# Attention with its probabilities transposed by DMA instead of TensorE

**Profile.** The page is one execution under the profiler, slowest core; times in us unless marked ns, Lnnn a source line. Parts: engine busy times, 40 slices in busy tenths (PEclk is TensorE's granted clock), DMA queues, the critical chain, the costliest instruction groups (busy, mean ns, idle before and its releaser), DMA issues.

```text
span 575.4 us, 13826 instructions
## 1 busy us (share of the span) xinstructions
PE 540.7 (94%) x4624; PEld 432.7 (75%) x4624; DVE 405.7 (70%) x1155; ACT 377.6 (66%) x1050; POOL 369.5 (64%) x317
## 2 busy tenths in 40 slices
PE   4888999999999999999999999999999999999854
PEld 4766777877787887778777888788878887888643
DVE  6987574487667766677668667766677767766877
ACT  3533574478667865787678766876688658856750
POOL 0546476356757776677657865786677657874365
PEclk9999999999999999999999999999999999999998
DMA  8530020032101410131013200320023102200043
GB/s 288 175 114 0 9 53 10 10 93 61 52 14 48 112 50 9 50 101 50 18 34 115 52 18 14 101 87 18 9 91 73 37 18 59 60 20 20 1 146 147
DMA packets 16017, 35.10 MB, mean 61 GB/s; under 512 B 3376, under 2 KB 4016, under 8 KB 15856
## 3 DMA queue, kind: packets, MB, share of 16 engines
q1 hardware_dynamic: 15552, 33.70, 20.0%
q10 hardware_dynamic: 432, 1.00, 0.4%
HBM read 24.60 MB, written 2.10 MB: 46 GB/s over the span
## 4 chain that ended last, share of the span: by engine, by line
PE 79%; DVE 14%; issue 3%; ACT 3%; DMA 1%; ACTq 0%; SPq 0%
PE bank L481 19%; PE bank L430 14%; PE bank L402 12%; PE bank L490 12%; PE bank L503 9%; PE bank L446 3%; PE bank L411 3%; DVE bank L1030 2%; PE bank L387 2%; PE bank L419 2%; PE bank L351 1%; DVE probsTl L1037 1%; DVE OTl L939 1%; PE bank L467 1%; DVE Ml L933 1%
## 5 line engine op out<-in xcount | busy, mean ns | idle before, releaser
L1030 DVE CUSTOM_DVE_ANT_0 bank<-bank,mask 128x128 f32<-128x128 f32 (+3 forms) x256 | 126.9, 496 | 121.3 <-PE bank L481 119.2
L652 ACT ACTIVATE probs<-bank,nmax 128x128 f32<-128x128 f32 (+3 forms) x256 | 135.4, 529 | 95.9 <-DVE nmax L1030 95.0
L789 POOL TENSOR_TENSOR ql<-q,qh 128x512 fp32r<-128x512 f32 x64 | 82.4, 1287 | 137.1 <-ACT qh L645 137.1
L661 ACT ACTIVATE probsTh<-bank 128x128 f16<-128x128 f32 (+3 forms) x256 | 110.5, 432 | 36.4 <-PE bank L490 34.6
L1037 DVE SCALAR_TENSOR_TENSOR probsTl<-bank,probsTh 128x128 f16<-128x128 f32 (+3 forms) x256 | 124.1, 485 | 8.0 <-ACT probsTh L661 6.3
L490 PE MATMUL bank<-ident,probs 128*128 128x128 f32 x640 | 120.6, 287 | 6.0 <-DVE probsTl L1037 3.3
L503 PEld LDWEIGHTS bank<-ch,probsTh 128*128 128x128 f16 x640 | 58.1, 98 | 57.4 <-issue 40.1
L481 PE MATMUL bank<-kTh,qh 128*128 128x128 f32 (+3 forms) x256 | 101.2, 395 | 0.0
L503 PE MATMUL bank<-ch,probsTh 128*128 128x64 f16 x640 | 84.9, 196 | 0.0
L763 POOL TENSOR_TENSOR q<-q,CQ 64x512 f32<-64x512 f32 x61 | 78.1, 1281 | 9.7 <-POOL QWl L753 2.7
L503 PE MATMUL bank<-ch,probsTl 128*128 128x64 f16 x640 | 83.0, 193 | 0.0
(11 more groups left out here) (135 smaller groups left out, 1101.7 us busy)
## 6 DMA issues: line engine op xcount, KB each, us to landing
Wbuf<-in_wp SPq DMA_DIRECT2D x16, 576.0 KB, 4.0
qs<-q SPq DMA_DIRECT2D x122, 64.0 KB, 2.0
Wbuf<-in_wp SPq DMA_DIRECT2D x16, 448.0 KB, 3.6
xin<-in_x SPq DMA_DIRECT2D x8, 256.0 KB, 4.7
Wbuf<-in_x SPq DMA_DIRECT2D x1, 2048.0 KB, 9.3
out<-acc SPq DMA_DIRECT2D x8, 256.0 KB, 2.0
Wbuf<-in_wb SPq DMA_DIRECT2D x1, 1024.0 KB, 8.3
Wbuf<-in_w ACTq DMA_DIRECT2D x2, 456.0 KB, 5.2
```

Of the source, the lines that this page charges most:

```text
L652: act.activation(Pr[n % 4][:, 0:w], sBank[n % 2][:, 0:w], ACT.Exp, bias=nmax[:, n % 8:n % 8 + 1], scale=-1.0, accum_out=sums[:, (u // 2) % ...
L661: act.activation(Ph[n % 4][:, 0:w], tBank[n % 2][:, 0:w], ACT.Copy, scale=PS).then_inc(s_ph, 1)
L789: pool.tensor_tensor(ql[u % 4][:, :], q32[u % 2][:, :], qh[u % 4][:, :].bitcast(f32), ALU.subtract)\
L1030: dve.tensor_tensor_reduce(sBank[n % 2][:, 0:w], sBank[n % 2][:, 0:w], mask[:, S - w:S], 1.0, -MASKED, ALU.add, ALU.min, nmax[:, n % 8:n % ...
```

**Starting point.**

- median of 3 runs: 577.69 us (577.07 to 577.81)
- the profiled execution: 577.19 us, span of the trace 575.4 us
- TensorE matmul busy: 540.7 us (94%), 4624 instructions
- VectorE / ScalarE / GpSimd busy: 405.7 (70%) / 377.6 (66%) / 369.5 us (64%)
- chain that ended last: TensorE 79%, VectorE 14%, issue 3%, ScalarE 3%, DMA 1%
- of it, TensorE at the transposes (line 490): 12%
- DMA: 35.10 MB, mean 61 GB/s

**Computes.**

```python
q = (rms_norm(xn @ wq_a.T) @ wq_b.T)            # 32 heads of 128 + 64
kv = xn @ wkv_a.T                               # 64 latent + 64 rotary
scores = (q_nope @ k_nope.T + rope(q_pe) @ rope(k_pe).T) * scale
probs = softmax(where(causal, scores, min))     # 512 x 512 for each head and sequence
out = (probs @ v) @ wo.T
x + out * silu(base(xn) + lora(xn))
```

**Change tried.** The 128x128 transposes on TensorE are gone. ScalarE writes the exponentials back into the score bank in PSUM, and now four banks hold scores, two of them formerly the transposes' banks. The high and low parts are made from there, before the transposition, into one float16 buffer that gathers a whole unit of four query tiles (20 blocks of 128x128: ten high, ten low). One DMA, issued from the SP queue once per unit, transposes that buffer into another; both are double. Scores run three steps ahead rather than two, the products with the latents five steps late rather than two. The weight loads are cut into four pieces issued in successive steps, and the SP queue's program is unrolled. The order of the last output projections is adapted, and the buffer for dynamic DMA descriptors is set smaller.

```diff
+LEAD, LAG = 3, 5
+PIECES = 4
...
+def first_block(n):
+
+    return (n % NQ) * (n % NQ + 1)
+
+
+BLOCKS = NQ * (NQ + 1)
...
-        sBank, tBank, oBank, rBank = bank[0:2], bank[2:4], bank[4:6], bank[6:8]
+        sBank, tBank, oBank, rBank = bank[0:4], bank[2:4], bank[4:6], bank[6:8]
...
-        Ph = [sb(f"probsTh{i}", [P, S], f16) for i in range(4)]
-        Pl = [sb(f"probsTl{i}", [P, S], f16) for i in range(4)]
+        PN = [sb(f"probsHL{i}", [P, BLOCKS * P], f16) for i in range(2)]
+        PT = [sb(f"probsT{i}", [P, BLOCKS, P], f16) for i in range(2)]
...
+            def transpose_probs(u):
+
+                sp.wait_ge(s_pl, NQ * (u + 1))
+                if u >= 2:
+                    sp.wait_ge(s_PV, NQ * (u - 1))
+                sp.dma_start_transpose(PT[u % 2][:, :, :], PN[u % 2][:, :]).then_inc(s_T[u % 2], 16)
+
+            for n in range(NN):
+                if n % NQ == NQ - 2:
+                    transpose_probs(n // NQ)
+                for kind, p in fillers(n // SPI, n % SPI):
                     if kind == "q":
-                        swap(it, p)
-                for kind, p in fillers(k, s - 3) if s >= 3 else ():
-                    if kind in ("A", "M") and p + 2 < NP:
-
-                        sp.wait_ge(s_drained, W(it, DR[kind, p], DPI))
-                        if kind == "A":
-                            sp.wait_ge(s_wr, W(it, p + 1, GP))
-                        nxt = p + 2 if isinstance(it, int) else sp.snap(it * GP + (p + 2 - GP * k))
-                        load(it, p, nxt, 0 if kind == "A" else 1)
-
-            for s in range(SPI):
-                step(0, 0, s)
-            with sp.Fori(1, NI - 2) as i:
-                for s in range(SPI):
-                    step(i, 1, s)
-            for k in (NI - 2, NI - 1):
-                for s in range(SPI):
-                    step(k, k, s)
+                        swap(p)
+                for j in range(PIECES):
+                    g = n - 3 - j
+                    for kind, p in fillers(g // SPI, g % SPI) if g >= 0 else ():
+                        if kind in ("A", "M") and p + 2 < NP:
+                            if j == 0:
+                                sp.wait_ge(s_drained, DR[kind, p])
+                                if kind == "A":
+                                    sp.wait_ge(s_wr, p + 1)
+                            load(p + 2, kind, j)
...
-                dst = sBank[n % 2]
+                dst = sBank[n % 4]
+                if n >= 4:
+                    pe.wait_ge(s_pl, W(it, n - 3, SPI))
...
-            def transposes(it, n):
-                pe.wait_ge(s_exp, W(it, n + 1, SPI))
-                if n >= 2:
-                    pe.wait_ge(s_pl, W(it, n - 1, SPI))
-                for k in range(n % NQ + 1):
-                    mm = pe.transpose(tBank[n % 2][:, k * P:(k + 1) * P], Pr[n % 4][:, k * P:(k + 1) * P], ident[:, :])
-                mm.then_inc(s_T, 1)
-
             def times_latents(it, n):
                 u, qt = unit_of(n), n % NQ
                 b, h, ob = (u // 2) % 2, u % 2, u // 2
-                pe.wait_ge(s_pl, W(it, n + 1, SPI))
+                pe.wait_ge(s_T[n // NQ % 2], W(it, 16 * (n // 8 + 1), 16 * SPI // 8))
                 if h == 0 and qt == 0 and ob >= 2:
                     pe.wait_ge(s_o, W(it, ob - 1, OPI))
                 dst = oBank[ob % 2][:, (qt * HP + h) * KL:(qt * HP + h + 1) * KL]
-                m, last = 0, 3 * (qt + 1) - 1
+                m, last, src, f = 0, 3 * (qt + 1) - 1, PT[n // NQ % 2], first_block(n)
                 for k in range(qt + 1):
-                    for a, c in ((Ph, ch), (Ph, cl), (Pl, ch)):
-                        mm = pe.matmul(dst, a[n % 4][:, k * P:(k + 1) * P], c[:, b * NQ + k, :],
+                    for j, c in ((f + k, ch), (f + k, cl), (f + qt + 1 + k, ch)):
...
-                transposes(it, n)
-                if n + 2 < NN:
-                    scores(it, n + 2)
+                if n + LEAD < NN:
+                    scores(it, n + LEAD)
                 for kind, i in fillers(k, s):
                     fill[kind](it, i)
-                if n >= 2:
-                    times_latents(it, n - 2)
+                if n >= LAG:
+                    times_latents(it, n - LAG)
...
-                act.activation(Pr[n % 4][:, 0:w], sBank[n % 2][:, 0:w], ACT.Exp, bias=nmax[:, n % 8:n % 8 + 1],
+                act.activation(sBank[n % 4][:, 0:w], sBank[n % 4][:, 0:w], ACT.Exp, bias=nmax[:, n % 8:n % 8 + 1],
                                scale=-1.0, accum_out=sums[:, (u // 2) % 4, qt * HP + u % 2:qt * HP + u % 2 + 1])\
                    .then_inc(s_exp, 1)
 
             def high_probs(it, n):
                 w = (n % NQ + 1) * P
-                act.wait_ge(s_T, W(it, n + 1, SPI))
-                if n >= 4:
-                    act.wait_ge(s_PV, W(it, n - 3, SPI))
-                act.activation(Ph[n % 4][:, 0:w], tBank[n % 2][:, 0:w], ACT.Copy, scale=PS).then_inc(s_ph, 1)
+                f = first_block(n) * P
+                act.wait_ge(s_exp, W(it, n + 1, SPI))
+                if n >= 8:
+                    act.wait_ge(s_T[n // NQ % 2], W(it, 16 * (n // 8), 16 * SPI // 8))
+                act.activation(PN[n // NQ % 2][:, f:f + w], sBank[n % 4][:, 0:w], ACT.Copy, scale=PS).then_inc(s_ph, 1)
...
-                high_probs(it, n)
+                if n + 2 < NN:
+                    exps(it, n + 2)
                 for kind, i in fillers(k, s):
                     if kind == "A":
                         high_rope_weights(it, i)
                 for item in fillers(k, s - 1) if s else ():
                     if item[0] != "q":
                         high(it, item)
-                if n + 2 < NN:
-                    exps(it, n + 2)
+                if n + 1 < NN:
+                    high_probs(it, n + 1)
...
-                dve.tensor_tensor_reduce(sBank[n % 2][:, 0:w], sBank[n % 2][:, 0:w], mask[:, S - w:S], 1.0, -MASKED,
+                dve.tensor_tensor_reduce(sBank[n % 4][:, 0:w], sBank[n % 4][:, 0:w], mask[:, S - w:S], 1.0, -MASKED,
...
-                dve.scalar_tensor_tensor(out=Pl[n % 4][:, 0:w], in0=tBank[n % 2][:, 0:w], scalar=PS,
-                                         in1=Ph[n % 4][:, 0:w], op0=ALU.mult, op1=ALU.subtract).then_inc(s_pl, 1)
+                dst, f = PN[n // NQ % 2], first_block(n) * P
+                dve.scalar_tensor_tensor(out=dst[:, f + w:f + 2 * w], in0=sBank[n % 4][:, 0:w], scalar=PS,
+                                         in1=dst[:, f:f + w], op0=ALU.mult, op1=ALU.subtract).then_inc(s_pl, 1)
...
-                if n + 2 < NN:
-                    row_max(it, n + 2)
+                if n + LEAD < NN:
+                    row_max(it, n + LEAD)
+                if s % 8 == 5 and n > 8:
+                    normalise_block(it, OPI * k + s // 8 - 1)
                 for item in fillers(k, s - 1) if s else ():
                     drain(it, item)
-                low_probs(it, n)
-                if s % 8 == 3 and n > 8:
-                    normalise_block(it, OPI * k + s // 8 - 1)
+                if n + 1 < NN:
+                    low_probs(it, n + 1)
```

More of the change, by code:

```diff
@@ L79, in fillers @@
         out.append(("A", pair + 1))
-    if s % 8 == 5 and OPI * it + s // 8 >= 1:
+    if s % 8 == 6 and OPI * it + s // 8 >= 1:
         out.append(("OT", OPI * it + s // 8 - 1))
@@ L96 @@
 DRAIN = [("out", NT * (NI - 1) + t) for t in range(NT)]
-DRAIN.insert(2, ("OT", NO - 1))
+DRAIN.insert(4, ("OT", NO - 1))
 RING = {}
@@ L192, in attention_kernel @@
         s_S, s_max, s_exp = sem("scores"), sem("row_max"), sem("row_exp")
-        s_T, s_ph, s_pl = sem("probsT"), sem("probsT_high"), sem("probsT_low")
+        s_ph, s_pl = sem("probs_high"), sem("probs_low")
+        s_T = [sem(f"probs_transposed{i}") for i in range(2)]
         s_PV, s_ri, s_o = sem("latent_out"), sem("row_sums_inverted"), sem("latent_out_normed")
@@ L239, in attention_kernel @@
         sig = [t[:, :] for t in q32 + qs + [CQ, SQ, bbb, lbT]]
-        Pr = [sb(f"probs{i}", [P, S]) for i in range(4)]
         osb = [sb(f"osb{i}", [P, NQ, P]) for i in range(2)]
@@ L266, in _, with load, load_all @@
                 load_x(t)
-            def load(it, p, pair, which):
-                if which == 0:
-                    sp.dma_start(WA[p % 2], wp[pair, :, 0:WAF]).then_inc(s_wa[p % 2], 16)
-                else:
-                    sp.dma_start(WM[p % 2], wp[pair, :, WAF:WAF + WMF]).then_inc(s_wm[p % 2], 16)
+            def load(p, which, j):
+                if which == "A":
+                    c, n = j * WAF // PIECES, WAF // PIECES
+                    sp.dma_start(WA[p % 2][:, c:c + n], wp[p, :, c:c + n]).then_inc(s_wa[p % 2], 16)
+                else:
+                    c, n = j * WMF // PIECES, WMF // PIECES
+                    sp.dma_start(WM[p % 2][:, c:c + n], wp[p, :, WAF + c:WAF + c + n]).then_inc(s_wm[p % 2], 16)
+            def load_all(p, which):
+                for j in range(PIECES):
```

(71 more changed lines are left out.)

**Effect.** Slower: a run takes 5.7% more time than it did.

The changed kernel took 611.03 us (median of 4 runs, 605.43 to 613.6) against 577.38 us before: 1.057 times as long, 95% interval 1.0496 to 1.0644. The forecast of 520 us missed in direction, and 611.03 us lies just above its range.

What follows compares the result with a forecast made beforehand. TensorE was taken to bound the kernel's middle: 577.7 us less 75 for removed transposes gives 503 us; with 10 to 30 us lost to two waits, the forecast was 520 us, range 488 to 610.

Steps and rivals of the forecast that it cites:

- 69 to 81 us for the removed transposes: TensorE: taking away all 640 transposes gives back about 81 us by the chain of waits, 69 us by the page's 12%.
- 6.3 us for a unit: TensorE's loop after the change: a unit lasts about 6.3 us, a step 1.6 us, if TensorE stays the limit.
- stays the limit: Condition on the gain: if TensorE still bounds the loop, the kernel ends near 577.7 - 75 = 503 us.
- 4.5 to 5.5 us from issue to landing: The added transposing DMA of 655 KB per unit: estimated 4.5 to 5.5 us, from a plain 576 KB load's 4.0 us.
- The slower way: Rival: the transposing transfer takes about 7 us, a unit 8.9 us, the kernel near 667 us; slower overall had chance 0.31.
- these two waits: Products waiting for the transfer, and the rotary exchange queued behind it with queries needed earlier: 10 to 30 us lost.
- behind the transfer in the same queue: The exchange of rotary rows, 2.0 us, stands behind the transposing transfer; no separate price given.
- 4.5 us of room: Last score to first product: five steps, about 8 us, some 3.5 used, leaving the transfer about 4.5 before TensorE waits.
- 64 us for each microsecond: Each microsecond of the transfer beyond its room before TensorE waits costs the kernel about 64 us.

**Why the prediction was wrong.**

**The main cause.** The one transposing DMA per unit costs 611.0 - 546.2 = 65 us (546.2 us is the kernel with the transfer left out and the products reading untransposed data, one run), twice the 31 us that removing TensorE's transposes gave. It brings two waits side by side. The tighter one: the DMA occupies the SP queue for about 3.1 us while it is issued, and the DMAs that exchange the rotary rows of a later query stand right behind it. They go out 3.14 us after the query's copy, 0.02 us before the change; GpSimd waits for them 65.4 us in 300, its rotation and low queries come late, and TensorE's scores wait. With the products reading untransposed data and the transfer still issued, so that they did not wait for its landing, the kernel took 604.5 us: 58 us over 546.2. The other wait is the products' for the landing: with the exchange left out the kernel took 592.3 us, 46 us over 546.2. So either alone would have cost most of the loss.

**TensorE's gain.** The prediction took 69 to 81 us for the removed transposes, 75 in its sum, and 6.3 us for a unit, on the condition that TensorE "stays the limit". From 180 to 420 us, in the kernel before, in the changed kernel and without the transfer (us, busy us and count of TensorE, its weight loads, VectorE, ScalarE, GpSimd; clock, DMA share, GB/s):

```profile
180.00:420.00 240.00, 239.59 (x2191) 191.41 (x2190) 168.15 (x486) 175.97 (x493) 168.75 (x137) 1.00 0.19 53
180.00:420.00 240.00, 208.00 (x1763) 161.85 (x1761) 157.56 (x458) 159.25 (x463) 160.98 (x130) 0.96 0.65 134
180.00:420.00 240.00, 224.72 (x2008) 176.36 (x2009) 177.53 (x524) 184.08 (x535) 183.92 (x150) 1.00 0.22 59
```

Without the transfer the query copies were 6.97 us apart (43 of them from 202.5 to 495.2 us), and TensorE was busy 224.7 of 240 us, which is 6.5 us a unit. So its work was sized nearly right, but only 577 - 546 = 31 us of the 75 reach the end: TensorE did not stay the limit. Once the transposes no longer fill its time, the scores' wait for the low queries (11.8 us in 300) and smaller waits for VectorE come to the fore.

**The transfer.** The prediction took 4.5 to 5.5 us from issue to landing; measured 4.9 us: right. The slower way that it named, a transfer of about 7 us, did not happen; the loss came at the duration that it took for the good case.

**The steps that failed** are two, of about equal size in the 91 us between 520 and 611. One is the gain above, 31 us and not 75. The other is "I expect to lose 10 to 30 us of the gain to these two waits": they cost 65 us. The prediction did name the exchange "behind the transfer in the same queue", but gave it no price of its own. The exchange lands after 2.0 us as before; what it loses is the time in which SP issues. In the trace of before SP takes 0.45 us for a plain load of 1024 KB and 0.45 for one of 32 KB, so nothing there showed an issue of 3.1 us. The queries, needed one step earlier after the change, had no slack for it: TensorE waits for them 11.8 us in 300 even without the transfer. The landing was mis-sized too: 4.9 us against the prediction's 4.5 us of room, at its 64 us for each microsecond, makes 26 us, and alone it cost 46.

**Two waits side by side.** The landing hides behind the exchange. With the exchange left out TensorE's wait moved over: 25.1 us in 300 for the transfer, 6.8 for the queries, where the changed kernel had 6.9 and 27.0. So curing one wait returned 19 of 65 us, and curing the other, with the products on untransposed data, 7. Turning the order round so that the exchange is issued ahead of the transfer took 686.8 us, since the transfer then waited for a query made behind the products of the transfer before. This does not test the predicted price of 64 us for each microsecond: the two issues, 0.47 + 0.59 = 1.06 us, make 68 us, near the 76 us lost, but the transfer started 2.0 us later, which makes 128, while the wait for the low queries fell from 27.0 to 3.9 us in 300. That 68 is near 76 is luck.

**The clock.** The prediction had no term for it. Before, the granted clock in the loop was 1.00; after, 0.96 from 180 to 420 us. In the chain of the changed kernel, the same five matmuls of a query took 1.15 us at 306 us and 2.13 us at 321 us, after TensorE had waited 1.85 us for the low queries and again for VectorE; single matmuls went from 0.39 to 0.63 us. The granted clock was 1.00 around 306 us and 0.50 from 321 to 323 us, that is 2.4 and 1.2 GHz. There a wait was paid again in the work behind it. The Trainium skill, in "TensorE: Matmul & The Clock Gate", section "HAM oscillation — how this bites in real kernels", describes kernels whose waits inside the loop move the clock up and down; this trace agrees, with 0.96. It is not the main cause but a part of it: 208.0 of 240 us at 7.88 us a unit is 6.8 us of TensorE for a unit, against 6.5 us at a clock of 1.00 without the transfer. The difference, 0.3 us for each of 64 units, is some 19 us of the 65, an estimate.

**What stays open.** With the exchange by a shuffle on VectorE and products five steps late the kernel took 585.6 us; with six steps the wait for the transfer was gone, but TensorE waited for VectorE's part of the output projections instead, and the kernel took 593.5 us. Both waits taken away with the transfer still issued and nothing else moved was not measured, so how much of the 39 us between 585.6 and 546.2 is the landing, the shuffle or the traffic is open. No variant with the transposing DMA came below the 577 us of before.

**What to carry to other kernels.**

A DMA that replaces work on an engine is paid for in three places: its time to landing, the time that its queue spends issuing it, and whatever stands behind it in that queue; before the change, ask which small, early-needed transfers share the queue. Where one engine was busy over 99% of the loop, taking a seventh of its work away gives back only what the next chains leave: read the slack of each feeding chain in steps, and shorten those steps by the expected gain before adding it up. When two waits stand side by side, removing one shows only the difference between them (19 and 7 us here); take both away at once to learn the whole (65 us).

**What the runs showed of the hardware that was not expected.**

SP was occupied 3.09 us (median from 200 to 500 us; 3.04 to 4.09) by the issue of one transposing DMA of 128 x 2560 two-byte values, against 0.38 us for a plain load and 0.59 us for the exchange of alternating rows. The bytes moved in 40 slices of 0.75 us, from 300 to 330 us of the changed kernel:

```profile
GB/s 0 0 159 213 217 218 154 87 0 0 0 0 180 213 217 217 135 87 172 163 252 25 197 215 218 215 117 91 191 181 212 3 120 213 217 217 178 104 141 172
```

The first burst holds one transfer (655 KB) and one exchange (2 x 64 KB): (159 + 213 + 217 + 218 + 154 + 87) x 0.75 = 786 KB. The transfer itself goes at about 217 GB/s. The Trainium skill, "DMA: Bandwidth & Descriptors", section "Latency and other measured facts", gives 261 GB/s for one kernel's transposing DMA with a non-contiguous middle dimension; the trace here has less. Issued from ScalarE's queue, the two DMAs of an exchange occupied that engine for 0.48 and 0.66 us, so moving them there is no cure where ScalarE stands in the chain. Nor did they land in 2.0 us there: with a transfer under way beside them they took 4.6 us, and the transfer 6.1 instead of 4.9. The shuffle of 64 x 512 values on VectorE took 0.74 us and needs no queue.
